# Square part of a fused weight matrix as a seven-product Strassen scheme over pairs of token tiles

**Profiler page.** How to read it: one execution, slowest core, us unless ns; L and a number is a source line. 1 busy time by engine, 2 the same in 40 slices (tenths; PEclk the granted TensorE clock), 3 DMA queues, 4 the chain that set the end, 5 groups by cost and what they waited for, 6 DMA issues and landing times.

```text
span 378.6 us, 5996 instructions
## 1 busy us (share of the span) xinstructions
PE 361.6 (96%) x2096; PEld 332.2 (88%) x2096; DVE 154.8 (41%) x439; ACT 91.3 (24%) x207; POOL 51.1 (14%) x61
## 2 busy tenths in 40 slices
PE   0996999999999999999999999999999999999995
PEld 0996998889888898998998989989989989899894
DVE  3777999971110263412422333333331350351220
ACT  3443441131211241211311312222122112121121
POOL 2000000000110022120320320311212122032000
PEclk9999899999999999999999999999999999999999
DMA  8999750010060020113313321421411611421111
GB/s 210 218 219 213 139 126 2 1 56 2 6 201 7 0 50 14 57 33 115 84 63 105 69 87 64 109 78 64 118 55 31 173 55 31 145 83 31 55 44 67
DMA packets 31383, 31.05 MB, mean 82 GB/s; under 512 B 12006, under 2 KB 27402, under 8 KB 31370
## 3 DMA queue, kind: packets, MB, share of 16 engines
q1 hardware_dynamic: 30634, 30.10, 30.3%
q10 hardware_dynamic: 736, 0.79, 0.8%
HBM read 21.29 MB, written 9.58 MB: 82 GB/s over the span
## 4 chain that ended last, share of the span: by engine, by line
PE 89%; DMA 4%; DVE 3%; SPq 2%; ACT 1%; issue 0%; ACTq 0%; DVEq 0%
PE ps L405 20%; PE ps L406 20%; PE ps L407 20%; PE ps L451 6%; PE ps L450 6%; PE ps L493 6%; PE ps L453 6%; DMA stage<-in_L_cond_W 4%; SPq L228 1%; DVE stage L729 1%; PE ps L485 1%; DVE w_lo L733 1%; PE ps L448 1%; PE ps L480 1%; SPq L220 1%; DVE w0m L746 1%
## 5 line engine op out<-in xcount | busy, mean ns | idle before, releaser
L405 PE MATMUL ps<-w_hi,w0m 128*128 128x256 f32 (+2 forms) x208 | 69.7, 335 | 12.6 <-DVE w0m L746 9.5
L407 PE MATMUL ps<-w_hi,w0m 128*128 128x256 f32 (+2 forms) x208 | 69.0, 332 | 0.0
L406 PE MATMUL ps<-w_lo,w0m 128*128 128x256 f32 (+2 forms) x208 | 68.9, 331 | 0.0
L405 PEld LDWEIGHTS ps<-w_hi,w0m 128*128 128x128 f32 x208 | 40.6, 195 | 14.8 <-DVE w_lo L733 12.7
L377 POOL TENSOR_TENSOR xT_lo<-stage,xT_hi 128x512 fp32r<-128x512 f32 x16 | 20.7, 1294 | 197.6 <-ACT xT_hi L593 196.4
L406 PEld LDWEIGHTS ps<-w_lo,w0m 128*128 128x128 f32 x208 | 40.6, 195 | 2.2
L407 PEld LDWEIGHTS ps<-w_hi,w0m 128*128 128x128 f32 x208 | 40.5, 195 | 2.1
L782 DVE SCALAR_TENSOR_TENSOR h_nat<-ps,h_part 128x16 f32<-128x16 f32 x16 | 2.8, 175 | 72.1 <-ACT h_part L593 72.1
L593 ACT ACTIVATE w_hi<-stage 128x512 fp32r<-128x512 f32 (+2 forms) x26 | 19.0, 761 | 53.7 <-PE ps L485 34.1
L777 DVE STREAM_TRANSPOSE stage<-stage 128x1024 f32<-128x1024 f32 x16 | 19.8, 1241 | 27.8 <-DMA stage<-in_x 27.8
L377 POOL TENSOR_TENSOR w_hi<-stage,w_hi 128x512 fp32r<-128x512 f32 x16 | 20.8, 1298 | 66.6 <-ACT w_hi L593 65.5
(11 more groups left out here) (125 smaller groups left out, 757.2 us busy)
## 6 DMA issues: line engine op xcount, KB each, us to landing
stage<-in_x SPq DMA_DIRECT2D x64, 128.0 KB, 2.9
out_y<-stage SPq DMA_DIRECT2D x15, 512.0 KB, 2.7
stage<-in_L_cond_W SPq DMA_DIRECT2D x58, 128.0 KB, 8.0
b0w<-bw_scratch SPq DMA_DIRECT2D x32, 72.5 KB, 2.3
bw_scratch<-stage SPq DMA_DIRECT2D x2, 512.0 KB, 3.0
stage<-in_L_cond_W ACTq DMA_DIRECT2D x6, 128.0 KB, 4.6
stage<-in_L_cond_A SPq DMA_DIRECT2D x4, 128.0 KB, 9.2
stage<-in_L_cond_lora_Bs SPq DMA_DIRECT2D x8, 64.0 KB, 2.6
```

Source lines behind the costliest of these rows:

```text
L405: nc.tensor.matmul(out_, x_hi, w_hi, start=first, stop=False, skip_group_check=shared)
L406: nc.tensor.matmul(out_, x_hi, w_lo, start=False, stop=False, skip_group_check=shared)
L407: return nc.tensor.matmul(out_, x_lo, w_hi, start=False, stop=last, skip_group_check=shared)
```

**Timings so far.**

- median of 3 runs: 380.25 us (380.24 to 380.64)
- profiled execution, its own time: 380.4 us
- its span: 378.6 us
- granted TensorE clock, mean: 0.995
- TensorE busy: 361.6 us, 96% of the span, 2096 matmuls
- VectorE busy: 154.8 us, 41%, 439 instructions
- ScalarE busy: 91.3 us, 24%, 207 instructions
- GpSimd busy: 51.1 us, 14%, 61 instructions
- share of TensorE in the chain that ended last: 89%
- TensorE idle for W0's first low part: 9.5 us, once

**Reference program.**

```python
# x: (8, 256, 1024); adapter ids and language ids: one per batch element
def layer0(x, s):                      # LoRA, R = 16, scaling 2
    return x @ W0.T + b0 + 2 * (x @ A0[s]) @ B0[s]
def layer1(x, lang):                   # routed LoRA, 8 experts of rank 16
    logits = x @ Wr.T + 5 * one_hot(lang)
    gates = two largest of softmax over the top 2, else 0
    h = x @ A1                          # 8 * 16 = 128 columns
    return x @ W1.T + 2 * (h * gates) @ B1
y = x + layer0(x, s)
out = y + layer1(y, lang)
```

**Patch.** Two tiles of a batch element form a pair, and x of the pair is a 2 × 2 block matrix: rows by tile, contraction by halves of 512. M's square part is 2 × 2 as well, columns G on one side and F with H on the other. The setup makes T1 = B12 - B11, T3 = B22 - B12, T2 = T3 + B11 and T4 = B21 - T2, with high and low parts of each, and VectorE makes S1 to S4 of x in each pair. Seven products of 12 matmuls each, all 512 columns wide, replace the eight. U2 and U3 are summed by VectorE from PSUM and a copy. A1, the router and A0 are a separate block of 304 columns (low parts, high parts, A0's both parts), two matmuls a chunk, one of 304 and one of 152 columns. The gate and the LoRA hidden values are worked out for two tiles at once; results of VectorE and ScalarE are stored in four pieces of 512 columns a pair. Memory is laid out by hand: the S parts and the T parts take the place of W1's.

The core of the diff (the setup of SBUF, semaphores, bank lists and load order is left out):

```diff
-            def columns_h(i, s, tile_zero=False):
...
-                    nc.tensor.matmul(bank[:, 0:HA], x_hi[:, k, :], w0m[:, k, H_LO:H_LO + HA], start=False, stop=False)
-                    nc.tensor.matmul(bank[:, 0:HA + R0], x_lo[:, k, :], w0m[:, k, H_HI:H_HI + HA + R0], start=False, stop=False)
...
+            def begin_ar(n, t, first_pair=False):
+                pe.wait_ge(x_lo_done, 2 * n + t + 1)
...
+                for k in range(KT):
+                    if first_pair and t == 0 and k >= HALF:
+                        pe.wait_ge(ar_lo_done, k + 1)
+                    def high():
+                        return nc.tensor.matmul(bank[:, 0:A_LO.stop], hi[:, k, :], ar_m[:, k, :], start=(k == 0),
+                                                stop=(k == KT - 1))
+                    if k == 0:
+                        high()
+                    nc.tensor.matmul(bank[:, AR_HI.start:A_HI.stop], lo[:, k, :], ar_m[:, k, AR_HI.start:A_HI.stop],
+                                     start=False, stop=False)
+                    if k:
+                        last = high()
+                last.then_inc(ar_begun, 1)
+
+            def strassen(bank, a, b, more=False):
+                for c in range(HALF):
+                    last = three(ps[:, bank, :], *a(c), *b(c), first=(c == 0 and not more), last=(c == HALF - 1 and not more),
+                                 shared=more)
+                return last
+
+            def pair(n, first_pair=False):
...
+                    begin_ar(n, t, first_pair)
+                if first_pair:
+                    pe.wait_ge(b11_lo_done, HALF)
+                    pe.wait_ge(t4_made, 2)
...
+                strassen(BANK_A, tokens(0, 0), m_part(0, HI, LO)).then_inc(p1_summed, 1)
+                pe.wait_ge(h_stacked, n + 1)
...
+                pe.wait_ge(s_lo_done, 4 * n + 1)
...
+                strassen(BANK_C, token_sum(S1), m_part(0, HI2, LO2)).then_inc(p5_summed, 1)
+                pe.wait_ge(hT_done, n + 1)
...
+                last.then_inc(ar_summed, 1)
+                pe.wait_ge(p1_copied, n + 1)
...
+                strassen(BANK_A, tokens(0, 1), m_part(1, HI, LO), more=True).then_inc(x_used, 1)
+                pe.wait_ge(p5_copied, n + 1)
+                pe.wait_ge(s_lo_done, 4 * n + 2)
...
+                strassen(BANK_C, token_sum(S4), m_part(1, HI2, LO2), more=True)
+                pe.wait_ge(s_lo_done, 4 * n + 3)
+                if first_pair:
+                    pe.wait_ge(t2_lo_done, HALF)
+                    pe.wait_ge(t4_made, HALF)
...
+                strassen(BANK_B, token_sum(S2), t_part(T2)).then_inc(p6_summed, 1)
+                pe.wait_ge(gated_done, n + 1)
...
+                if first_pair:
+                    pe.wait_ge(t4_lo_done, HALF)
...
+                strassen(BANK_D, tokens(1, 1), t_part(T4)).then_inc(x_used, 1)
+                pe.wait_ge(u2_made, n + 1)
+                pe.wait_ge(s_lo_done, 4 * n + 4)
...
+                strassen(BANK_B, token_sum(S3), t_part(T3), more=True).then_inc(p7_summed, 1)
+                add_lora0(0, BANK_C, on_n2)
...
+                pe.wait_ge(g_lo_done, n + 1)
...
+                add_lora1(0, BANK_C, on_n2)
...
+            def make_s(n):
+                dve.wait_ge(x_turned, 2 * n + 2)
...
+                nc.vector.tensor_tensor(out=s1, in0=a[1][0], in1=a[1][1], op=ALU.add).then_inc(s_made, 1)
...
+                nc.vector.tensor_tensor(out=s2, in0=s1, in1=a[0][0], op=ALU.subtract).then_inc(s_made, 1)
+                nc.vector.tensor_tensor(out=s3, in0=a[0][0], in1=a[1][0], op=ALU.subtract).then_inc(s_made, 1)
...
+                nc.vector.tensor_tensor(out=s4, in0=a[0][1], in1=s2, op=ALU.subtract).then_inc(s_made, 1)
...
+            def last_columns_of_t(i):
+                dve.wait_ge(m_summed, M_READY[HALF + i])
+                nc.vector.tensor_tensor(out=b12[:, i, F:2 * F], in0=ps[:, M_BANKS[HALF + i][1], 0:H], in1=b12[:, i, F:2 * F],
+                                        op=ALU.subtract).then_inc(t3_made, 1)
...
+            for i in range(2):
+                ar_low(i)
+                last_columns_of_t(i)
+                lower_low(i)
+                t_low(T2, i)
+                t_low(T3, i)
+                make_t4(i)
+                t_low(T4, i)
...
+            with dve.Fori(1, PAIRS - 1) as n:
+                for j in range(4):
+                    s_low(n, j)
+                stack_h(n)
+                gate(n)
+                for t in range(2):
+                    turn_x(n + 1, t)
+                dve.wait_ge(out_stored[3], 16 * n)
+                make_u2(n)
+                g_low(n)
+                make_s(n + 1)
+                dve.wait_ge(out_stored[2], 16 * n)
+                make_u3(n)
+                finish(n)
```

More of the change, by code:

```diff
@@ L74, in build @@
[L74 to L82, removed]
+        a0_raw = sb("a0_raw", [P, KT, R0])
@@ L190, in bank_g @@
[L190 to L205, removed]
+        W0_HALVES = (slice(0, HALF), slice(HALF, KT))
@@ L320, in _ @@
-            sp.wait_ge(bw_stored, 64)
+            sp.wait_ge(bw_lo_done, 3)
+            for part in range(2):
+                sp.dma_start(bw_scratch[:, part, :], bw[part][:, :]).then_inc(bw_stored, 16)
+            sp.wait_ge(b1_turned, 2)
+            load_x(0, 1)
+            sp.wait_ge(bw_stored, 32)
             sp.wait_ge(b0w_cleared, 1)
             load_b0w(0)
[L323 to L332, removed]
-                load_b0w(n)
-                store_out(2 * n - 1, 1)
@@ L335, in _ @@
[L335 to L340, removed]
+            fetch_pair(1)
+            with sp.Fori(1, PAIRS - 1) as n:
+                sp.wait_ge(b0w_used, n)
+                load_b0w(n)
+                store_pair(n - 1)
+                fetch_pair(n + 1)
@@ L342, in _ @@
+            sp.wait_ge(b0w_used, PAIRS - 1)
+            load_b0w(PAIRS - 1)
+            store_pair(PAIRS - 2)
+            store_pair(PAIRS - 1)
+            for q in range(4):
+                sp.wait_ge(out_stored[q], 16 * PAIRS)
         @block.gpsimd
@@ L401, in _, with three @@
+            with pool.Fori(1, PAIRS) as n:
+                pool.wait_ge(ar_begun, 2 * n)
+                split_a0(n)
+                x_low(n, 0)
+                x_low(n, 1)
         @block.tensor
         def _(pe):
-            def three(out_, x_hi, x_lo, w_hi, w_lo, first, last=False, shared=False):
-                nc.tensor.matmul(out_, x_hi, w_hi, start=first, stop=False, skip_group_check=shared)
-                nc.tensor.matmul(out_, x_hi, w_lo, start=False, stop=False, skip_group_check=shared)
-                return nc.tensor.matmul(out_, x_lo, w_hi, start=False, stop=last, skip_group_check=shared)
+            def three(out_, a_hi, a_lo, b_hi, b_lo, first, last=False, shared=False):
+                nc.tensor.matmul(out_, a_hi, b_hi, start=first, stop=False, skip_group_check=shared)
+                nc.tensor.matmul(out_, a_hi, b_lo, start=False, stop=False, skip_group_check=shared)
+                return nc.tensor.matmul(out_, a_lo, b_hi, start=False, stop=last, skip_group_check=shared)
@@ L409, in w0_part, with product @@
             def w0_part(m, k):
                 return w0m[:, m, k * P:(k + 1) * P], w0m[:, m, D + k * P:D + (k + 1) * P]
-            def product(parts, bank, columns, at=0):
+            def product(parts, bank, w, columns=None, at_=0):
+                columns = columns or slice(0, w[0].shape[-1])
                 width = columns.stop - columns.start
                 for k in range(KT):
-                    last = three(ps[:, bank, at:at + width], *parts(k), w1_hi[:, k, columns], w1_lo[:, k, columns],
+                    last = three(ps[:, bank, at_:at_ + width], *parts(k), w[0][:, k, columns], w[1][:, k, columns],
@@ L452, in columns_h @@
                     if k:
-                        last = nc.tensor.matmul(bank[:, 0:HA + 2 * R0], x_hi[:, k, :], w0m[:, k, H_HI:H_HI + HA + 2 * R0],
-                                                start=False, stop=(k == KT - 1))
-                last.then_inc(h_summed, 1)
-            def columns_f(s):
-                x_hi, x_lo = x_parts(s)
-                for k in range(KT):
-                    three(bank_f(s)[:, 0:F], x_hi[:, k, :], x_lo[:, k, :], mf_hi[:, k, :], mf_lo[:, k, :], first=(k == 0))
@@ L462, in columns_g @@
-            def columns_g(s):
-                x_hi, x_lo = x_parts(s)
-                for k in range(KT):
-                    last = three(bank_g(s)[:, 0:G], x_hi[:, k, :], x_lo[:, k, :], w0m[:, k, G_HI:G_HI + G],
-                                 w0m[:, k, G_LO:G_LO + G], first=(k == 0))
-                return last
-            def turn_h(i):
-                pe.wait_ge(h_stacked, i + 1)
-                nc.tensor.transpose(h_bank, h_stack[:, :, :].rearrange("p a b -> p (a b)"), ident[:, :]).then_inc(h_turned, 1)
@@ L487, in lora1 @@
-            def lora1(i, s):
-                pe.wait_ge(g_lo_done, i + 1)
```

(176 more changed lines are left out.)

782 lines of the change are left out of this document (441 added, 341 removed).

**After the run.** Run time went down by 3.1%.

| | before | changed kernel |
|---|---|---|
| median of 4 runs | 380.25 us | 367.73 us (367.33 to 369.58) |
| ratio, 95% interval | | 0.9686 (0.9646 to 0.9726) |
| span of the profiled execution | 378.6 us | 365.9 us |
| TensorE busy | 361.6 us | 345.0 us |
| VectorE busy | 154.8 us | 233.1 us |

The kernel is 3.1% faster, 12.5 us by the medians; the forecast was 19.75 us. By the ratio the time is 368.3, just over the upper bound of 368.

What follows compares the result with a forecast made beforehand. The prediction took TensorE to bound the kernel from 9.5 us on: 380.25 - 24 for eight pairs + 3 of first-pair stalls is 359, and 1.5 for a narrow-matmul floor makes 360.5 us likeliest, range 356 to 368.

Steps and rivals of the forecast that it cites:

- TensorE's stream alone sets the time of the token stage: Token stage: TensorE sets the time from 9.5 us on, so 24 us saved over eight pairs lie on its chain.
- VectorE's and ScalarE's new work would stall nothing in steady pairs: Steady pairs: VectorE's work comes to some 17 of 26.8 us, mostly a product ahead of use, so no stall.
- the gain of a pair: Each pair on TensorE: matmuls fall from 25.5 to 22.5 us, so a pair loses 3.0 us.
- The block for A1, router and A0: Each pair: 16 matmuls at 304 columns and 16 at 152, priced by columns at 3.47 us.
- such a floor: Narrow 152-column matmuls: possible minimum of 0.114 us, 0.037 more each, 4.7 us for 128; 1.5 added.
- 3 us of stalls: Before the first pair: VectorE makes T2, T3, T4 and low parts, about 5.9 us a block row against 4.3 of products.
- its way to slower: Every pair: VectorE's in-order queue misses the products' deadlines by over 3 us, giving 387 us; chance of slower 0.04.
- The tail: Kernel's end, behind the pairs: claimed to stay about the same.

**Why the prediction was right about the direction and 7 us too low.**

The main cause of the 12.5 us is the product that TensorE no longer does. The forecast said that TensorE's stream alone sets the time of the token stage. That held: in six steady steps TensorE was busy for 165.85 of 165.85 us, and with an eighth product of 12 matmuls put back into each pair the step rose from 27.64 to 30.36 us, by the full price of the product, and the kernel took 388.35 us, more than the 380.54 of the kernel before beside it. A steady pair costs 27.64 us where two tiles cost 29.8, and eight of them give 17.3 us.

The forecast said that VectorE's and ScalarE's new work would stall nothing in steady pairs. That held as well: VectorE was busy for 90.5 of those 165.85 us, and no wait of TensorE lies in them.

The first term that was mis-sized is the gain of a pair, 3.0 us forecast and 2.16 measured. The block for A1, router and A0 was summed by columns as 3.47 us and takes 4.03 (251.12 to 255.15, the pair's start being one step before 278.76). A couple of a 304-column and a 152-column matmul takes 0.25 us, not 0.217. Columns are not what it pays for: with the narrow matmul cut to 16 columns the couple still took 0.25 us and the step 27.63; with it widened to 304 columns the couple took 0.28, which is the columns' own price, and the kernel 371.18 us. So the 304 columns cost their 0.14 us and the narrow matmul a floor of about 0.11, whether it has 152 columns or 16, and 0.11 is also the distance between the 128-column transposes of the kernel before. The forecast had named such a floor as open, with 4.7 us at stake, and added only 1.5; it cost 0.56 a pair, 4.5 us.

That the floor is the loading of the stationary operand is an inference that the traces support: the starts of the weight loads stay 0.11 and 0.14 us apart with 152 columns and with 16, while two matmuls can start 0.03 apart; but no run changed the number or the size of the loads. The Trainium skill, TensorE: Matmul & The Clock Gate, section Back-to-back issue gap, says that the spacing of a stream of weight loads and matmuls is set by both operations, and gives about 81 ns a matmul for 128 columns. The start times of the loads fit the first; for the second the measured 109 ns of the transposes decide.

The other 0.28 us of a pair are not fully traced. Some 0.23 of them are in matmuls of 512 columns: three of the seven products start theirs 0.231 us or more apart instead of 0.227, and LoRA 1's twelve take 2.81 us instead of 2.72. Why was not tried, and the kernel before has such stretches too (eleven of them took 2.57 us from 369.72 to 372.29).

The second is the first pair. The forecast had 3 us of stalls there, all from the chain that makes the T parts, and nothing from the loading of the next pair's x. The T chain cost 1.8 us, with a wait of 1.5 for a low part of A1 that stood behind T's pieces in VectorE's queue; the stretch up to LoRA 0 of the second pair lost 8.7 us in all. This is the step that failed: the forecast judged VectorE's work by its amount, which was right for the steady pairs, and for the first pair never asked when x of the next pair could be loaded. That VectorE's queue would miss deadlines was its way to slower, but in every pair; it happened in the first pair alone.

How it came about: the slots of the next pair's x hold the S sums until their last low part is made, and in the first pair this one comes late, at 152.75 us. So x arrived late, its turn held up the low part of the gated values, and TensorE idled for 3.3 us. Behind that the granted clock was at half for part of the way, 0.58 in the mean from 162 to 166 us, and 12 matmuls took 4.45 us instead of 2.81. Then VectorE's S sums took 2.75 and 2.89 us instead of 0.69 beside GpSimd's low parts of x, and TensorE waited 0.9 us for h; whether the one caused the other was not tried, and the wait stayed at 0.9 with the loads moved, where only one sum was slow. The step from the first to the second pair took 34.5 us instead of 27.64. Of these 6.9 us the waits (3.3, 0.9 and 0.4) and the clock's 1.6 make 6.2.

With nothing changed but the even tile and A0 loaded after three of the four low parts, the kernel took 364.31 us (0.9593 of the kernel before, against 0.9686 for the change as it is). With only VectorE's and ScalarE's order changed, so that the gated values go first, it took 368.66 us, and TensorE waited 3.9 us for x's low part instead. Both together gave 364.82. So the time of the loads is the cause of about 3 us, and the queue's order is only where it showed. Some 2 us over a steady step stay in that stretch (29.9 against 27.64), with the waits of 0.8 for the gated values and 0.9 for h.

The tail was forecast as about the same and is 1.9 us shorter: before, the turn of the last tile's gated values, the wait for them and LoRA 1 came behind the last product, from 372.6 to 374.9 us, while in the changed kernel LoRA 1 is part of its own pair and the gate is ready. The setup is 2.2 us shorter, of which at least 1 us is scatter in the arrival of W1. These two, 4.1 us that were not forecast, hide part of the shortfall: the steady pairs are 6.7 us behind the forecast (5.2 with the 1.5 that it had added for the floor) and the first pair 5.7. Without them the error would have been 11 us and not 7.

**What to carry to other kernels.**

- Price a matmul by its columns only while it and its neighbours are wide enough. Two steady stretches of different width give the line, and a row of narrow ones gives the floor; take for each matmul the larger of the two. Here that is 0.14 for the wide and 0.11 for the narrow one, 0.25 for the couple.
- When buffers are shared to make room, follow for each one the last reader, the load behind it and whoever waits for that load, in the first round above all, where the steady order does not hold yet. Here about 3.5 us (0.9593 against 0.9686 of 380) hung on the moment at which two loads were issued.
- Count a stall of TensorE above what it idles: here 3.3 us of idle cost another 1.6 at the lower clock.

**What the runs showed of the hardware.**

- A couple of matmuls with 304 and 16 columns and one with 304 and 152 both take 0.25 us; with 304 and 304 it takes 0.28. In the first two the starts of the weight loads are 0.11 and 0.14 us apart in turn, and 128-column transposes start 0.109 apart.
- After waits of 3.3 and 3.9 us TensorE's granted clock fell to its lower level, 1.2 of 2.4 GHz, for some us (means of 0.58 and 0.53 in the windows behind them). After waits of 1.5 us at the start of the first pair it fell in three kernels (0.81, 0.50 and 0.83 in three windows of 4 us with the narrowed matmul) and stayed full in three others. In the setup it fell after waits of 1.7 to 2.4 us for W1's low part in three kernels (0.79 from 36 to 44 us). At the start of the first pair this cost 1.6 to 3.1 us, between kernels whose steady step is the same.
- A sum on VectorE with both inputs in SBUF took 2.75 and 2.89 us instead of 0.69 while GpSimd subtracted in SBUF; the GpSimd instruction took 2.83 instead of 2.4. The Trainium skill, SBUF — State Buffer, section Who interferes with whom, states that a VectorE instruction with two SBUF inputs contends with a GpSimd instruction that reads SBUF; the trace agrees. Each of the two slow sums ended some 0.55 us behind the GpSimd instruction that had begun before it; the S1 sum, which began 0.16 us ahead of GpSimd's, took 0.75, and results read from PSUM beside GpSimd in later pairs took their 0.69.
